# Row stores of a graph network's attention passes: from ScalarE's queue to SyncE's, five groups back

**Profiler page.** How to read it: one execution, slowest core, us unless ns; L and a number is a source line. 1 busy time by engine, 2 the same in 40 slices (tenths; PEclk the granted TensorE clock), 3 DMA queues, 4 the chain that set the end, 5 groups by cost and what they waited for, 6 DMA issues and landing times. The chain is left out here.

```text
span 6802.9 us, 102789 instructions
## 1 busy us (share of the span) xinstructions
PE 4887.0 (72%) x23586; PEld 3561.4 (52%) x23586; DVE 4978.1 (73%) x8422; ACT 2530.5 (37%) x4330; POOL 4325.7 (64%) x4380
## 2 busy tenths in 40 slices
PE   1788888846888888457777766777775677777488
PEld 1667676735766676334444433444443455445355
DVE  5777777746777777569998876998996599889711
ACT  0455555534555555323333322333332233333200
POOL 3776767637777766267777657777774677777500
PEclk9677777657767777579999878999997688888799
DMA  5655555525555555157776646676773577777666
GB/s 212 143 147 145 142 144 143 139 56 141 144 144 148 141 143 141 54 131 180 179 182 172 165 119 145 178 183 173 178 180 101 136 191 191 186 185 189 167 229 210
DMA packets 1543547, 1067.59 MB, mean 157 GB/s; under 512 B 746802, under 2 KB 1360184, under 8 KB 1543344
## 3 DMA queue, kind: packets, MB, share of 16 engines
q1 hardware_dynamic: 846236, 486.00, 26.4%
q0 software_dynamic: 140192, 282.81, 18.5%
q10 hardware_dynamic: 556916, 296.64, 14.7%
HBM read 686.65 MB, written 463.12 MB: 169 GB/s over the span
## 5 line engine op out<-in xcount | busy, mean ns | idle before, releaser
L651 POOL DMA_INDIRECT rows<-table,ix x4080 | 4036.7, 989 | 1519.2 <-issue 1229.6
L724 PE MATMUL ps<-cst,den 128*128 128x128 f32 x1224 | 385.8, 334 | 832.3 <-DVE num L876 739.7
L676 PEld LDWEIGHTS ps<-cst,rows 128*128 128x128 f32 x4896 | 671.9, 204 | 457.7 <-issue 457.7
L914 ACT ACTIVATE rows<-ps 128x512 f32<-128x512 f32 x1020 | 605.8, 594 | 819.5 <-PE ps L725 812.8
L897 ACT ACTIVATE arg<-dl 128x512 f32<-128x512 f32 x510 | 321.4, 630 | 1563.1 <-DVE dl L842 1111.1
L801 DVE TENSOR_TENSOR_SCAN ex<-fl,ex,ps 128x512 f32<-128x512 bf16 x510 | 646.4, 1267 | 228.5 <-PE ps L685 228.4
L724 PEld LDWEIGHTS ps<-cst,den 128*128 128x128 f32 x1224 | 197.2, 161 | 1046.8 <-issue 921.0
L676 PE MATMUL ps<-cst,rows 128*128 128x128 f32 x4896 | 741.1, 296 | 0.0
L721 PE MATMUL ps<-cst,den 128*128 128x128 f32 x1632 | 460.2, 376 | 343.9 <-ACT rows L914 209.7
L725 PE MATMUL ps<-cst,num 128*128 128x128 f32 x2040 | 655.5, 332 | 0.0
L876 DVE TENSOR_TENSOR_SCAN num<-ps,num,pv 128x512 f32<-128x512 f32 x510 | 648.9, 1272 | 0.0
(11 more groups left out here) (275 smaller groups left out, 9011.9 us busy)
## 6 DMA issues: line engine op xcount, KB each, us to landing
ends<-rows ACTq DMA_DIRECT2D x1020, 256.0 KB
fl<-flags SPq DMA_DIRECT2D x1020, 128.0 KB
xd<-spread SPq DMA_DIRECT2D x1020, 128.0 KB
counts<-M SPq DMA_DIRECT2D x610, 200.0 KB
rows<-table,ix POOLq DMA_INDIRECT x4080
TT<-counts SPq DMA_DIRECT2D x12, 3200.0 KB, 11.0
rows<-counts SPq DMA_DIRECT2D x12, 3200.0 KB, 11.3
spread<-arg SPq DMA_DIRECT2D x51, 512.0 KB, 10.6
```

Source lines behind the costliest of these rows:

```text
L651: pool.indirect_dma_start(out=Gt[s][:, j, h, :], out_offset=None, in_=table[:, :], in_offset=on_axis0(ix[s][:, k:k + 1])) \
L676: last = pe.matmul(cols, rows, ident, start=False, stop=(j == J - 1))
L724: pe.transpose(out[:, i, :, 1, :], part, ident)
L914: act.activation(O[s][:, :, 2 * k:2 * k + 2, :], pN[:, :].rearrange("p (j c f) -> p c j f", j=2, c=2), ACT.Copy) \
```

**Starting point.**

| what | value |
|---|---|
| median of 3 runs | 6803.6 us (6790.6 to 6818.5) |
| profiled execution, its own time | 6804.69 us |
| its span | 6802.9 us |
| busy: PE, DVE, ACT, POOL | 72%, 73%, 37%, 64% of the span |
| 170 to 1390 us (gat1): DVE, ACT busy; granted clock | 871.36, 637.66 us; 0.70 |
| 1390 to 2720 us (gat2): DVE, ACT busy; granted clock | 905.04, 660.27 us; 0.69 |
| 2890 to 3910 us (tc1): DVE, ACT busy; granted clock | 868.74, 329.25 us; 0.92 |
| 5270 to 6290 us (pt): DVE, ACT busy; granted clock | 864.53, 331.69 us; 0.80 |
| DVE copy of the roots (L362) waits for PE L357 | 129.3 us, 65 times |
| SPq flags load (L618) waits for DVE maxima L835 | 2257.3 us, 477 times |

**Task.**

```python
x = _layernorm(x + gat(...))        # two convolutions: gat1, gat2
x = _layernorm(x + transformer(...))# two convolutions: tc1, tc2, with edge_attr_32
x = _layernorm(x + point(...))      # one convolution: pt, with an MLP of edge_attr_3
x = _layernorm(x + lightgcn(...))   # gc1, gc2
# one convolution of the first three kinds:
m = segment_max(e, dst);  w = exp(e - m[dst])
out = segment_sum(w * value[src], dst) / segment_sum(w, dst)
```

**Modification.** The two store issues of a group leave `evacuate` on ScalarE. SyncE gets them: in step `c`, behind the loads of group `c` and ahead of the two count stores, it issues the stores of group `c - 5`, once they are evacuated. The last five groups' stores follow behind the walk, between the remaining count stores.

```diff
@@ pass_sp
+            to = ends.rearrange("(c g j p) f -> c g p j f", c=2, g=G, j=J)
+
+            def store(it, c):
+                s = c % U
+                sp.wait_ge(sem("evacuated"), 2 * count(kind, it, c))
+                for h in range(2):
+                    sp.dma_start(to[h, ds(B * it + c, 1)].rearrange("a p j f -> p (a j) f"), O[s][:, h, :, :]) \
+                        .then_inc(sem(f"stored{s}"), 16)
...
                 if kind == "pt":
                     sp.dma_start(ea[s][:, :], dist[ds(g, 1), :, :].rearrange("a p j -> p (a j)")) \
                         .then_inc(loaded, 16)
+                if not (isinstance(it, int) and B * it + c < 5):
+                    store(it, c - 5)
                 if kind in COUNTED:
                     count_store(sp, kind, it, c, -9)
                     count_store(sp, kind, it, c, -8)
 
             walk(sp, step, head(kind))
-            if kind in COUNTED:
-                for k in range(-7, 0):
-                    count_store(sp, kind, 0, G, k - 2)
+            for c in range(G - 5, G):
+                if kind in COUNTED:
+                    for k in (2 * (c - G) + 3, 2 * (c - G) + 4):
+                        if k < 0:
+                            count_store(sp, kind, 0, G, k - 2)
+                store(0, c)
@@ pass_act, evacuate
-                if k == 1:
-                    act.wait_ge(sem("evacuated"), m)
-                    for h in range(2):
-                        act.dma_start(to[h, ds(B * it + c, 1)].rearrange("a p j f -> p (a j) f"), O[s][:, h, :, :]) \
-                            .then_inc(sem(f"stored{s}"), 16)
```

More of the change, by code:

```diff
@@ L891, in pass_act @@
             gat = kind.startswith("gat")
-            to = ends.rearrange("(c g j p) f -> c g p j f", c=2, g=G, j=J)
             def exponentiate(it, c):
```

**Effect.** The edit cost 2.6% of the run time.

The changed kernel takes 6983.8 us, median of 4 runs (6983.36 to 6995.77), beside 6811.05 us for the kernel before, median of 4: a ratio of 1.0262, 95% interval 1.0235 to 1.029. The span of its profiled execution is 6981.5 us, 178.6 us more than before.

A forecast was written before the change was run, and what follows sets the result against it. VectorE's waits were taken to set the time: for ScalarE in gat passes, for count-store buffers elsewhere. The sum was 6803.6 - 20 + 105, about 6885 us; predicted 6880 us, range 6760 to 7000.

The forecast's parts named there:

- The gain in the gat passes: Gat passes: two store issues leave ScalarE, for which VectorE waits in 67 groups; 20 us gained, bound 80 us.
- The mechanism: Gat passes: freed from waiting for ScalarE, VectorE next waits for TensorE at the roots, so only a quarter, 20 us, is gained.
- The place of the loss: SyncE's queue: row stores ahead of count stores delay VectorE's next add; margin already used up in 70 groups, 47.3 us.
- 70 x 1.5 is 105 us: Groups with count stores: 70 adds that already waited each wait 1.5 us longer, 105 us, more if other storing groups join.
- the 2 us of delay: SyncE's count stores: about 1 us later issue plus 2 us more delay from row data, 0.5 of it absorbed.
- The strongest way to the other side: Count stores still land in time and the whole 1.2 us is saved in 67 gat groups: 6725 us.
- The rival: Raised after the result, no chance given: row stores hold up SyncE's next index load, so GpSimd starts late.

**Why the prediction was right in its direction and wrong in its size.**

Forecast were 6880 us, about 76 more; the change cost 173 (6811.05 to 6983.8), near the upper end of the range. **The main cause: in the three passes with counts, SyncE issues the row stores ahead of the count stores, which makes the count stores 2.0 us later, and VectorE's next add waits for its buffer.** With the count stores put first and nothing else altered, the kernel took 6781.25 us, 0.998 of the time before, and VectorE's wait for them went from 200.5 to 4.8 us.

The gain in the gat passes was taken as 20 us out of a bound of 80, since VectorE would wait for TensorE next. The mechanism held: 88.8 us less waiting for ScalarE, 74.9 us more for TensorE's roots, with only the gat passes changed. The gain itself did not come: that kernel's ratio was 0.9989 (interval 0.9972 to 1.0005), and its two gat passes took 1180.2 and 1181.7 us, beside 1177.9 and 1182.1 before.

The place of the loss was right: the margin between count store and add. The step that failed is the term of the sum for it, "70 x 1.5 is 105 us" (1.5 us more for each of the 70 adds that waited before): VectorE's waits for count stores grew by 153.2 us, and the three passes by 156.6. The term had the adds behind a store that is not made at nothing. A count store has a condition, a full window, and the trace tells the two kinds apart: of the 610 issues 196 took 0.34 us or more, as many as there are windows, and 414 took 0.13 us or less. Sorted by the store that each add waits for:

| adds that waited | before | after |
|---|---|---|
| for a store that is made | 62, 43.0 us | 91, 154.9 us |
| for a store that is not made | 8, 4.3 us | 89, 45.6 us |

The first kind cost 111.8 us more, near the 105 of the term, but that is luck: an add that waits now waits 1.7 us in place of 0.7, 1.0 more and not 1.5, and there are 91 of them. The second kind cost 41.3 us that no term had. The sum had even taken its margin from this kind, a pair of count stores in tc1 at 3314.60 us and the add at 3316.99: that add waits for the first store of the pair, whose issue took 0.11 us. In two groups of tc1 after, the two kinds stand side by side:

```profile
3459.86 2.14 SPq L590 DMA_DIRECT2D counts<-M  x2
3460.11 0.63 DVE L579 SCALAR_TENSOR_TENSOR M<-M,same,ps 128x400 f32<-128x400 f32 x1 [0.85 <-DMA counts<-M]
...
3479.65 2.21 SPq L590 DMA_DIRECT2D counts<-M  x2
3482.24 0.63 DVE L579 SCALAR_TENSOR_TENSOR M<-M,same,ps 128x400 f32<-128x400 f32 x1 [2.79 <-DMA counts<-M]
```

Both adds wait for the first store of the pair. In the second group it is made (0.34 us of issue), and the add starts 2.59 us after it, the time in which 200 KB land. In the first group it is not made (0.08 us), and the add starts 0.25 us after it: it was waiting for SyncE to come to the store at all. Of the some 410 adds of this kind 8 waited before and 89 after; those had been safe only because SyncE came early enough.

How the 2 us of delay was made up was wrong too, and that the size came out is luck: about 1 us of issue and 1 us of data ahead in the queue were forecast. From the end of the load of edge attributes, the last of a group's loads, to the count store it was 1.74 us before and 3.71 after, and all of that passes on SyncE ahead of the issue. Of the 2.0 us more, 1.25 us are the two issues with their addresses (median of the groups), and 0.7 us are the two values that SyncE reads ahead of each count store (which window, and whether it is full), which took 0.69 and 0.57 us in place of 0.27 each. The size of the row stores seems to take part there: behind two transfers of 4 KB in the same place the reads took 0.28 and 0.27 us. Why they are slower no run shows. The landing of a full window did not get longer. Before:

```profile
3457.31 2.27 SPq L590 DMA_DIRECT2D counts<-M  x2
...
3460.19 0.63 DVE L579 SCALAR_TENSOR_TENSOR M<-M,same,ps 128x400 f32<-128x400 f32 x1 [0.28 <-DMA counts<-M]
```

That is 2.88 us, beside 2.59 behind 512 KB of rows. And with the two transfers of 4 KB, the rows left to ScalarE, the kernel took 7043.54 us (1.0354). Half of its waiting for count stores stands behind the turns of SyncE's loop, where that kernel's SyncE lost 2.9 to 4.8 us each time; apart from these it was 145.7 us, beside 32.9 before and 174.0 after the change. The Trainium skill (DMA: Bandwidth & Descriptors, Issuing engines are not separate DMA queues) says that DMAs of all issuing engines share the same 16 engines, and that another issuing engine only saves the sequencer's time, "which is usually small relative to the DMA itself". The trace agrees that what moved to SyncE is its sequencer's time; but here those 2.0 us a group cost 2.6% of the kernel.

The strongest way to the other side, count stores in time and 1.2 us saved in 67 gat groups (6725 us), failed in both halves. Where the count stores did come in time, put ahead of the row stores, the kernel gained 0.2%, not 80 us.

The rival, that late index loads held GpSimd up, fell: with the index load put ahead of the row stores the kernel took 7034.4 us, more than the changed one, since that issue, too, stood ahead of the count stores. GpSimd's longer waits for indices (100.9 to 218.1 us in the three passes) are a consequence; with the count stores put first, and the index load still behind the row stores, they were 68.1 us.

**What to carry to other kernels.**

SyncE worked through its program in order here, and each issue put into it delayed what followed: two row stores moved the count store from 1.74 to 3.71 us behind a group's last load, and an index load ahead of them to 4.35. Ask of every transfer behind a new issue who waits for it, and how much margin it has. Count as endangered also those adds that show no wait yet, and conditional stores that aren't made: their signal came about 0.25 us after the issue, but only when the engine got to them (89 adds, 45.6 us). Put stores that nobody waits for soon, such as rows needed after the pass, last in the step. The Trainium skill (Perfetto Trace Analysis, DMA Optimizations) says that in loops it may make sense to give inputs to one engine and outputs to another; here one engine for both cost nothing once the order was right (1.0005 with index loads, count stores and row stores in this order).

**What was not expected of the hardware.**

At the turn of its six-group loop SyncE loses time, and how much differs between kernels and between passes. In pt before, then in pt after, at a turn:

```profile
6066.58 2.25 SPq L590 DMA_DIRECT2D counts<-M  x2
6072.12 0.37 SPq L599 DMA_DIRECT2D ix<-in_src_g  x1
```

```profile
6042.00 2.13 SPq L590 DMA_DIRECT2D counts<-M  x2
6044.80 0.37 SPq L599 DMA_DIRECT2D ix<-in_src_g  x1
```

From the last count store to the index load it is 3.29 us before and 0.67 us after, against about 0.2 us within the loop. Over all turns it is 3.3 to 4.1 us in pt of the kernel before, but 0.6 to 0.7 us in its tc1 and tc2. In the changed kernel it is 0.7 us in all three passes, and so it is with the count stores first (there from the row stores, which come last). With the two transfers of 4 KB it is 2.9 to 4.8 us at all 42 turns, and half of that kernel's waits for count stores, 149.1 of 294.8 us, fall in the 12 us behind them. That may be why it was slower than the changed one.

It also bears on pt. With the count stores put first tc1 and tc2 took 1054.5 and 1036.5 us, as before (1055.9 and 1036.4), and pt took 1025.9 instead of 1048.6. So the change's growth in pt, 35.8 us, is counted from a pass that lost time at its turns, and the 0.2% that the swap gained may be these turns and not ScalarE's freed time. No run isolates the turn. The Trainium skill (Runtime: NRT & Kernel Launch, Instruction fetch mechanics) says that a taken branch whose target lies outside the window of instructions held forces a fetch before execution goes on. The gaps at the turn would fit; no run here shows the fetch.
